# One core, four layers over 8192 tokens: warp taps kept as planes, router applied to x, a third half tile per expert block, and GpSimd multiplying every fourth image's windows

## The diff under test

- **Planes.** The weights `w_hat`, the products and the sums have their three taps as three contiguous planes. They lay side by side before. The sums over taps read contiguous rows, and the last reduction becomes two additions over a pair of images.
- **GpSimd.** Of each group's fourth image GpSimd makes the 32 products, in chunks of four between its other work, into a tile of its own (`w_prod_last`).
- **Router on x.** The logits are the attention weights times (x times the router). The four transposed products `c1_T` and their copy by ScalarE go.
- **Three half tiles.** The last three tiles of each block (`HALVES`) hold 128 rows. The plan sends the first two of them to the two halves of a full tile where the full tiles of the block have not run out.
- **Layer norm.** Two fused VectorE operations per tile, with gamma before the inverse deviation, take the place of three.
- **Order.** All five order strings are new.

```diff
     "vector":
...
     "gpsimd":
-        "gggggggggggggggggggggfggfgggfgggggggggggsgsfsgsggsfggfggggggggfgsgsggsfgsgfgggggggggggfgsggfsgsgsfsggggggggggsgs"
...
+        "gggggggggggggggggmgmmgmmggmmgmgggggfggggggmgfmmgmmggmfmgmgggggfggggggmgfmmgmmggmfmgmsgsggsgsgfggggggmgfmmgmmggmf"
...
-    return P if TFIRST[TBLOCK[n] + 1] - n <= 2 else TILE
+    return P if TFIRST[TBLOCK[n] + 1] - n <= HALVES else TILE
...
+        MP = sb("w_prod_last", IPX * TAP * TAP)
...
+        def shifts(a, par, engine):
+            _, shift = nc.values_load_multi_w_load_instructions(
+                woff[par][0:1, a * PX:(a + 1) * PX], engines=[engine], min_val=0, max_val=(WX - TAP) * WY + WY - TAP,
...
+            return shift
+        def product(to, shift, a, k):
+            return (ap(to, k * NG, [[1, NG], [IPX, TAP], [IPX * TAP, TAP]]),
+                    ap(V, shift + a * IWIN, [[WLEN, NG], [WY, TAP], [1, TAP]]),
+                    ap(H, HY + (a * PX + k) * NG, [[1, NG], [0, TAP], [QPX, TAP]]))
...
-                    for k in range(PX):
-                        if k and k % GI == 0:
-                            yield
-                        win = ap(V, shift[k] + a * IWIN, [[WLEN, NG], [WY, TAP], [1, TAP]])
-                        hy = ap(H, HY + (a * PX + k) * NG * TAP, [[TAP, NG], [0, TAP], [1, TAP]])
-                        out3 = ap(M, k * NG * TAP * TAP, [[TAP * TAP, NG], [TAP, TAP], [1, TAP]])
-                        ins = v.tensor_tensor(out3, win, hy, ALU.mult)
-                    yield from ch.spaced(ins)
-                    col = C[:, (a % 2) * IPX * TAP:(a % 2 + 1) * IPX * TAP]
-                    row = lambda k: ap(M, k, [[TAP, IPX * TAP]])
+                    if a < QI - 1:
...
+                        for k in range(PX):
+                            if k and k % GI == 0:
+                                yield
+                            ins = v.tensor_tensor(*product(M, shift[k], a, k), ALU.mult)
+                        yield from ch.spaced(ins)
+                    else:
+                        dve.wait_ge(E["prod"], q + 1)
+                    Ma = M if a < QI - 1 else MP
+                    col = ap(C, (a % 2) * IPX, [[2 * IPX, TAP], [1, IPX]])
+                    row = lambda k: ap(Ma, k * IPX * TAP, [[IPX, TAP], [1, IPX]])
                     yield from ch.spaced(v.tensor_tensor(col, row(0), row(1), ALU.add))
                     yield from ch.spaced(v.tensor_tensor(col, col, row(2), ALU.add))
                     if a % 2:
...
+                        both = ap(C, 0, [[2 * IPX, TAP], [1, 2 * IPX]])
+                        hx = ap(H, (a - 1) * IPX, [[QPX, TAP], [1, 2 * IPX]])
                         yield from ch.spaced(v.tensor_tensor(both, both, hx, ALU.mult))
+                        yield from ch.spaced(v.tensor_tensor(C[:, 0:2 * IPX], C[:, 0:2 * IPX], C[:, 2 * IPX:4 * IPX], ALU.add))
...
-                            v.tensor_reduce(o, ap(C, b * IPX * TAP, [[GI * NG * TAP, GJ], [NG * TAP, GI], [TAP, NG], [1, TAP]]),
-                                            AX.X, ALU.add).then_inc(E["part"], 1)
...
+                        v.tensor_tensor(o, term(0), term(4 * IPX), ALU.add).then_inc(E["part"], 2)
...
-                    ins = v.tensor_scalar(CB[:, u * D:(u + 1) * D], CB[:, u * D:(u + 1) * D], mv[:, 2 * u:2 * u + 1],
-                                          mv[:, 2 * TT + u:2 * TT + u + 1], ALU.subtract, ALU.mult)
...
+                    ins = v.scalar_tensor_tensor(cu, cu, mv[:, 2 * u:2 * u + 1], GB2[:, 2 * u * D:(2 * u + 1) * D],
+                                                 ALU.subtract, ALU.mult)
...
+            def multiply(q):
+                par, a = q % 2, QI - 1
+                yield
+                pool.wait_ge(s_win[a], 16 * NG * (q + 1))
+                pool.wait_ge(s_off[par], 8 * (q - par) + 16)
+                pool.wait_ge(E["hat"], 2 * q + 2)
+                after(pool, E["part"], QI * q)
+                shift = shifts(a, par, mybir.EngineType.Pool)
+                for k in range(PX):
+                    if k and k % (GI // 2) == 0:
+                        yield
+                    ins = gp.tensor_tensor(*product(MP, shift[k], a, k), ALU.mult)
+                ins.then_inc(E["prod"], 1)
...
+                s.copy(XR[:, :], A1[:, QT:QT + TT * EXP]).then_inc(E["a_xr"], 1)
...
-                act.wait_ge(E["a_cp"], q + 1)
-                s.copy(C1T[:, :], A1[:, :]).then_inc(E["a_cT"], 1)
...
+                for u in range(TT):
+                    for d in range(NDB):
+                        last = te.matmul(A1[:, QT + u * EXP:QT + (u + 1) * EXP], XTA[:, d * QT + u * P:d * QT + (u + 1) * P],
+                                         router[:, d * EXP:(d + 1) * EXP], start=(d == 0), stop=(d == NDB - 1))
...
-                for d in range(NDB):
-                    for u in range(TT):
-                        last = te.matmul(A1[:, d * QT + u * P:d * QT + (u + 1) * P], X[:, u * D + d * P:u * D + (d + 1) * P],
-                                         ET[:, u * P:(u + 1) * P], start=True, stop=True)
...
+                for u in range(TT):
+                    last = te.matmul(A1[:, u * EXP:(u + 1) * EXP], ET[:, u * P:(u + 1) * P], XR[:, u * EXP:(u + 1) * EXP],
+                                     start=True, stop=True)
```

More of the change, by code:

```diff
@@ L57 @@
 VIRT = 2 * EXP
+HALVES = EXP - 1
 XLO, YLO = -WX, -WY
@@ L113 @@
[L113 to L117, removed]
@@ new lines @@
+        "wawawfafafawwwaaaaaaaaafffaarffffffwwwwwfwwwcwwwfwwfafwffawwwwawawawfwfawawawfafwfawawaaafffaaaaaaaafpapappppppp"
+        "pppfpfpfppffwwwwwfwwwcwwwfafafwwffawawawwfwwwawawfawawawawfafawfwaaffaaaafaaaaaffffffewwwwwwfwcwwwwfwwfafwffeaww"
+        "wwawawawwfawawafawawafafawfwaaaffaafaeaaaaapppfpppppppfpfpfppppffwwwwwfwecwwwwfwfafwwffawewwawawafwwwwfawawafafw"
+        "fawawaawaaaffaaafeaaaaaffffffewwwfwwwwwcwwwwwfafafwffwwaweawawwwwfwwfawabfafwfawawbaaarfffaaaaaaaaefaaafffffwwww"
+        "fwwwwcwweawfafwwfwffawawawwfwwwwfeawawfafwfawawawaaaaaaaafffaaaaapfpppppbfpfbfepbppbpffpppppwfwbwwwewwcawawwbwww"
@@ new lines @@
+        "awfawfafeffwlawflawlalfawawawfafabfwfffabawfawawawfawfawrfaaaafflwfwwwwwwwceawawflfwflfflawwlawawfwwflwwawawfbfa"
+        "fbaffbawfebawfaaawawfawflfawlalalwaaffaaawwbwwfwwlbwwecwlfwfwfaffawwlawflawlalwfbwbfawfawfffawawarawfleaaawfawaw"
+        "awfafafwawaaaaffwwlwlwlwlwfwwbwbebflfbfcfbwwaflalflwwflawawabwlfwfwfwawffawafawfelawawaaawawflfalfalwlawaffaaaaa"
+        "ppppppppppppepfpwpwpwwlwwbwbarcawwwelwlawwflaflfafwfwwbawlbefbawbflblalflfafwawawffaawlawfawawfbawawawaaaafafflf"
+        "fwwwwwwflcelblwlbwrwawawwwfawfawfafflwwwwawawawfelaflalalaawwawawbawbfbfafabawaaaaalfffbfllllfefwfbwwlwwwffwwwlc"
@@ new lines @@
+        "wwwwffwfwflfflwlwlbwbwfarawwefwawawfafwfffwlwwaaafaaaaaflllleaaaaaaaawawaawfwfwfbbbbfflblflflflffwwwwewfwfawwfba"
+        "lcfwfwfawawffawwlwwwfawawlflalwlfefafwawawwaaawffawawawawawbawbaclfaraapwpwpwpwwelpwlplwlfpfpfpffpwpwpwpwlbpabpb"
+        "pabflelblflwwwawlawabwwflfwfweaffaaaaaaaflflwlwlwefwfwfffwawlawawawawawwlawlflalawaawcwwwblbfrfefwffwwlwlflblbwb"
+        "wblfbwwflfafwafffbaaaffffbwlfflblelrawawfawawawawaacwwawawawwlbawfbfbfafbawlblelfflawawawaafwwlwwfbfwfffwlwlflal"
+        "awwfwlaaawwewwwflfafaaaaaaawlfflclwlwbwfbfarfawfawfawwawelawawawawaawwwlwlfflwlwfawbablbwbfwfwfbaaafflelllwwwawa"
@@ new lines @@
+        "wafawlbfacawfafawlfwwwwwffawawawalalawlelbfbfarfafwffawaapwpwpwfpwpwplpfpwpwpwpwpppwplelplwlwfwfwfwffwwlbebfbwbb"
+        "lflwlwlcwwlbawawlfwefawfawawwwwwfflwlwlwlffefwfwfaaaaaalaallalalaaaawawawawaawffwlfwbwbfrfwfelffalalwlwwwlwawawa"
+        "wwwbflbcbfbawawfbfafweawffbbabawraawwawawaaaalflflflfffaaaaawwwwlfwwbfbwlbwlblblfefcfffwwwawwlbfawwfwawawalwlwlw"
+        "lawlfawefafwffawawawaawlafafawafafafwwlaflalwlafaawwbfbwrcwlwwefwfwwalalfblfblbfwbafbawawfwwlwawawawaflelalalaaf"
+        "wfwwwwbwlffaaaawawawwwaaaaappppppfflfpfpfpfwpwpwpwpwlpflelplpbfbwrwwfwfwfffwcfwwwlfewfffwlwlwlwlfbfbwebwblbwwwww"
@@ new lines @@
+        "wwflflflflfblewlwwwcwwwwlelalwlawwwwawawawwwlwwawawalawalalalaaaaaeablbaraaaaafflllflbflbfabfffabwlfbwfawawawwfw"
+        "bfwfffweawacbabawralalalawwlffwfwfwbfbwbwlbwawaaabaaaaaalalfflelfwwlbfwfwfffwwwlwwlwlwlfawawflaaaeflffffwlawlawl"
+        "alawbfbafaraafwfcflwwwawawelawlalalawawawawaaflbbbbwwbwawlalelwlwwwwwawawlawwbawawawawawawclaawawawawlawlelalawb"
+        "awbawaraappppppppppppppfpplflelllffffffflbbebfbblffllllbffelffffffllllfefffffflffllllfffblbreffwwwlwlwlwlwwwwbwb"
+        "lbfbfbfwfwfwlwwbwwwwwewlwlblwlbwrwwwaalaaabbwbelblblwlawawawbawlawawwaawwwwllellaalaffaaaaafaaaflffffflflllfffaf"
@@ new lines @@
+        "falebabaarllllaaaaaaaalbbbbffbfffellllblaaaaafaaaaaalllllbebaralaaallallaaaaaaaelababafbaabaabaflelalalapppppppp"
+        "lpppppbpfpfpffflfefflflfllffefffflffllllflfbbfrffffaallflelbfbbaabablfblfffflflllbbaraaaeaaaalllllbbabaablbaaaaa"
+        "aaallellblaalaaallllalaaaeaaabablrllllaaaaabababaabaalblplplppppppppepppppplblllllelllblblrelblblblelbbllbelllll"
```

(121 more changed lines are left out.)

113 lines of the change are left out of this document (22 added, 91 removed).

## What the kernel has to compute

```python
xp = c * gx - s * gy + dx; yp = s * gx + c * gy + dy           # L0 cond: rigid warp of each image
out = gather(iy0, ix0) * (wy0 * wx0) + gather(iy0, ix1) * (wy0 * wx1) \
    + gather(iy1, ix0) * (wy1 * wx0) + gather(iy1, ix1) * (wy1 * wx1)
x = x + ffn0(out)                                              # quantised weights and activations
p = softmax(where(mask, scores[:, None, :], -1e30), -1)        # L1 cond
pooled = einsum('bjl,bld->bjd', p, hidden) / cnt[..., None]
logits = pooled @ wr + br                                      # L1 ffn: router, 4 experts, best 2
topk_vals, topk_idx = top_k(logits, 2); gates = softmax(topk_vals)
y = gelu(xf @ w1[e] + b1[e]) @ w2[e] + b2[e]                   # of the chosen experts
x = x + (gates * (y_sel - c_sel + c_sum)).sum(1)
adapted = hidden + relu(hidden @ w1l + b1l) @ w2l + b2l        # L2 cond, weights by language
x = x + fourier_ffn((adapted - mean) * rsqrt(var + eps) * gamma + beta)
x = x + ffn3(x @ W[cat] + b[cat])
```

## The kernel as it stood

| | |
|---|---|
| median of three runs | 2787.69 us |
| profiled execution, its own time | 2781.92 us |
| its span | 2780.1 us |
| TensorE matmuls busy | 2194.7 us (79%) |
| VectorE busy | 1941.4 us (70%) |
| ScalarE busy | 1703.2 us (61%) |
| GpSimd busy | 976.7 us (35%) |
| mean granted TensorE clock | 0.899 |
| VectorE share of the chain that ended last | 30% |
| TensorE share of that chain | 29% |
| VectorE, contiguous product of 128x768 (line 841) | 956 ns each, 64 of them |
| VectorE, the layer norm's product with gamma (line 1083) | 691 ns each, 32 of them |

### One profiled run, no edit

One profiled execution on the slowest core, in us unless ns is written; L12 is line 12 of the kernel. 1 busy time (PEld: TensorE's weight loads), 2 busy tenths in 40 slices (PEclk: granted clock), 3 DMA queues, 4 the chain that ended last, 5 costly groups with the idle time before them and its releaser, 6 DMA issues.

```text
span 2780.1 us, 51201 instructions
## 1 busy us (share of the span) xinstructions
PE 2194.7 (79%) x12308; PEld 1683.0 (61%) x12308; DVE 1941.4 (70%) x7924; ACT 1703.2 (61%) x2791; POOL 976.7 (35%) x1092
## 2 busy tenths in 40 slices
PE   4003498885988588888988888889888889999976
PEld 2002276763766466676676666767666668788753
DVE  3447666778877777877887878888887876543443
ACT  0013355565777566675767777777767767775652
POOL 0124333434433443445443344344444430310110
PEclk9555599996999799999999999999999999999986
DMA  4542334435344355444444454545455445545431
GB/s 155 220 139 64 102 111 126 122 104 153 94 145 115 119 148 149 132 134 139 135 149 127 139 147 134 166 141 161 137 143 156 143 134 159 171 148 171 145 114 55
DMA packets 293876, 378.58 MB, mean 136 GB/s; under 512 B 127138, under 2 KB 236615, under 8 KB 278604
## 3 DMA queue, kind: packets, MB, share of 16 engines
q1 hardware_dynamic: 262576, 299.64, 35.6%
q0 software_dynamic: 28672, 68.21, 8.7%
q10 hardware_dynamic: 2332, 7.47, 0.7%
HBM read 292.53 MB, written 74.24 MB: 132 GB/s over the span
## 4 chain that ended last, share of the span: by engine, by line
DVE 30%; PE 29%; issue 13%; ACT 6%; DVEq 6%; DMA 5%; SPq 5%; POOL 1%; another core or an unknown queue 0%; ACTq 0%; POOLq 0%
PE bank L1521 9%; DVE w_prod L832 9%; PE bank L1537 8%; DVEq L823 5%; DMA w_win<-in_windows,w_idx 3%; PE bank L1415 2%; DVE front_tile_stats L884 2%; PE bank L1421 2%; PE bank L1403 2%; SPq L678 2%; DVE w_cols L836 2%; DVE hidden_front L880 2%; DVE w_cols L837 1%; DVE hidden_back L1116 1%; PE bank L1591 1%
## 5 line engine op out<-in xcount | busy, mean ns | idle before, releaser
L1159 POOL DMA_INDIRECT w_win<-in_windows,w_idx x512 | 518.6, 1013 | 706.2 <-DMA w_win<-in_windows,w_idx 505.5
L832 DVE TENSOR_TENSOR w_prod<-w_win,w_hat 128x36 f32<-128x36 f32 x4096 | 522.9, 195 | 284.8 <-issue 275.5
L1537 PE MATMUL bank<-moe_w,moe_hidden_T 128*128 x2688 | 672.8, 392 | 25.3 <-DVE moe_y L1032 19.6
L1521 PE MATMUL bank<-moe_xT,moe_w_tile 128*128 128x256 f32 (+1 forms) x3008 | 670.0, 367 | 8.3 <-ACT moe_xT L1318 8.0
L1521 PEld LDWEIGHTS bank<-moe_xT,moe_w_tile 128*128 128x128 f32 x3008 | 533.2, 196 | 87.2 <-ACT moe_xT L1318 12.6
L1537 PEld LDWEIGHTS bank<-moe_w,moe_hidden_T 128*128 128x128 f32 x2688 | 499.6, 195 | 114.4 <-issue 50.3
L1335 ACT ACTIVATE moe_hidden_T<-bank,moe_b 128x256 f32<-128x256 f32 (+1 forms) x752 | 296.1, 447 | 193.3 <-PE bank L1521 154.8
L1335 ACT ACT_TABLE_LOAD x145 | 186.0, 1283 | 77.6 <-PE bank L1521 72.0
L1179 POOL DMA_INDIRECT moe_in_sorted<-c,rows x128 | 134.7, 1052 | 243.9 <-issue 86.8
L1193 POOL DMA_INDIRECT moe_y_back<-moe_out_sorted,rows_back x128 | 126.6, 989 | 262.2 <-DVE rows_back L1042 107.0
L1415 PE MATMUL bank<-L_w_ternary,q1T_front 128*128 128x512 fp8e4 x256 | 87.7, 428 | 99.7 <-DVE hidden_front L880 87.5
(11 more groups left out here) (257 smaller groups left out, 4028.1 us busy)
## 6 DMA issues: line engine op xcount, KB each, us to landing
moe_w_tile<-in_moe_w SPq DMA_DIRECT2D x94, 1024.0 KB
L_cond_W<-in_L_cond_W SPq DMA_DIRECT2D x128, 256.0 KB
adapters<-in_adapter SPq DMA_DIRECT2D x128, 192.5 KB
moe_x<-moe_in_sorted SPq DMA_DIRECT2D x74, 256.0 KB
moe_out_sorted<-moe_y SPq DMA_DIRECT2D x74, 256.0 KB
gamma_beta<-in_gamma_beta SPq DMA_DIRECT2D x128, 128.0 KB
w_win<-in_windows,w_idx POOLq DMA_INDIRECT x512
moe_in_sorted<-moe_w_tile SPq DMA_DIRECT2D x8, 1024.0 KB, 12.5
```

Of the source, the lines that this page charges most:

```text
L832: ins = v.tensor_tensor(out3, win, hy, ALU.mult)
L1159: gp.indirect_dma_start(out=V[:, g_ * WLEN:(g_ + 1) * WLEN], out_offset=None, in_=t["windows"], in_offset=bass.IndirectOffsetOnAxis(ap=idx ...
L1521: last = te.matmul((H0, H1)[r % 2][:, (f % FPU) * TILE:(f % FPU) * TILE + width(n)], W1[n % 3][:, d * F + f * P:d * F + (f + 1) * P], XT[: ...
L1537: last = te.matmul(Y[:, u * D:(u + 1) * D], hT[:, (f % (2 * FPU)) * TILE + u * P:(f % (2 * FPU)) * TILE + (u + 1) * P], ap(moe2, weight + ...
```

## A guess before measuring

The prediction took TensorE and VectorE together as the bound, with TensorE bounding after the change: 2788 minus TensorE's 110 us, counted nearly in full with little of VectorE's surplus, gives about 2680 us, range 2590 to 2780 us.

## Measured

Run time went down by 3.0%.

The kernel after takes 2701.8 us against 2787.66 us, medians of ten runs each: a ratio of 0.9697 with a 95% interval of 0.9677 to 0.9718, 86 us less. Later runs were made on chips where the kernel before took 2791 to 2802 us, so they are compared by their ratios to it.

The account below looks back on a forecast made before the run.

Parts of the forecast that it names:

- a cut on one engine alone is stopped by the other: Mid-run, TensorE and VectorE both nearly full: the time follows both, so cutting one alone would be stopped by the other.
- TensorE's 110 us: TensorE's narrowed tiles and dropped transposed products: about 110 us less, mostly where it is 80 to 95% full.
- VectorE's surplus: VectorE's cut of 250 us against TensorE's 110 us: little of the surplus counted, since TensorE then bounds.
- The transposed products: Router on TensorE: 8 matmuls a group at 0.147 us dropped, 38 us for 32 groups.
- The half tiles: Expert tiles on TensorE: a narrowed tile saves 7.4 us, 74 us for ten blocks.
- VectorE's relief: VectorE's small products, sums over taps and layer norm: 250 us less in all.
- The products, with their issue: Warp on VectorE: 0.195 us a product with issue, so 1024 fewer take away 200 us.
- The sums: Sums over taps on VectorE: at some 550 ns, an estimate, the two give back about 33 us.
- The layer norm: Layer norm on VectorE: gives about 20 us.
- GpSimd's price: Small products on GpSimd: 0.3 to 0.4 us for one, 10 to 13 us a group.
- its gaps: GpSimd's waits of 1 us for each gather to land: chunks of four products fill them, so most is hidden.
- The rival of 2830 us: GpSimd products at 0.7 us or more: inverse roots some 15 us a group late, GpSimd bounds; slower given 0.09.

Follow-up runs that it names:

- run 40: Not a label: the kernel before without the fourth image's 32 products took 40 us less, a ratio of 0.9857.
- run 15: Not a label: the kernel before with the third half tile alone took 15 us less, a ratio of 0.9947.

## Looking back

### Why the time was forecast well and its reason was not

**The main cause.** Of the 86 us the largest part came from the 1024 small products of every fourth image leaving VectorE. With them back on VectorE in the kernel after, it took 1.8% more, 51 us; with them left out of the kernel before, under its own order strings and with TensorE's work unchanged, it took 1.4% less, 40 us. VectorE's work held TensorE up: TensorE's waits that end with VectorE rose by 56 us in the first run and fell by 27 us in the second. Both engines had looked about as full (239.5 and 235.6 us busy of 300 in the middle of the run), and VectorE also lost 275.5 us over the run to issue at these products, which no busy share shows.

This does not make VectorE the one engine that sets the time. With the products left out of the kernel before, VectorE had 188 us less of busy time and issue and the run 40 us, about a fifth; with the third half tile alone TensorE had 49 us less of busy time and the run 15 us, nearly a third; in the kernel after, 180 us put back on VectorE cost 51, and 52 us put back on TensorE, with two half tiles again, cost some 7. The forecast's remark that a cut on one engine alone is stopped by the other is borne out for both. The products paid most because their cut was the largest.

**The step that failed: counting TensorE's 110 us nearly in full, and little of VectorE's surplus, on the ground that TensorE then bounds.** The forecast of 2680 us was 2788 minus TensorE's cut, and 2702 came out, inside the range of 2590 to 2780. But TensorE's cut was worth little. The third half tile alone took 49 us of busy time from TensorE in the kernel before and 15 us from the time; put back to two in the kernel after, where VectorE was relieved, it cost some 7 us, within the noise. The transposed products put back as idle work took 39.1 us and cost nothing. Most of what TensorE did less, it waited more: with the half tile alone it idled 636.0 us against 585.4. Its waits for VectorE's hidden rows, for example, stayed or grew:

```profile
PE bank L1425 <- DVE hidden_front L884: 87.4, 39, 8.0
PE bank L1425 <- DVE hidden_back L1126: 32.5, 23, 4.1
```

These lines of the view of waits (us in all, times, longest) are from the kernel before with the half tile alone. In the kernel before they were 87.5 and 24.9 us. All its rows added up, 16 of the 51 us went to waits that end with VectorE, 17 to ScalarE and 14 to issue, so the cut was not lost to VectorE alone. That the whole change took 76 us from TensorE's busy time and 80 us from the span was a coincidence of sums, and that the forecast came within 22 us was luck.

**TensorE's cut itself** was put at 110 us and measured at 76. The rows that changed, by line and shape over the whole span, in the kernel before and then in the kernel after:

```profile
L1537 PE MATMUL bank<-moe_w,moe_hidden_T 128*128 x2688 | 672.8, 392 | 25.3 <-DVE moe_y L1032 19.6 <-ACT moe_hidden_T L1335 3.9 <-issue 0.4
L1521 PE MATMUL bank<-moe_xT,moe_w_tile 128*128 128x256 f32 x2368 | 581.7, 390 | 4.7 <-ACT moe_xT L1318 4.5
L1521 PE MATMUL bank<-moe_xT,moe_w_tile 128*128 128x128 f32 x640 | 88.3, 282 | 3.6 <-ACT moe_xT L1318 3.4
...
L1476 PE MATMUL bank<-xT_front,x_front 128*128 128x128 f32 x256 | 38.5, 298 | 3.8 <-ACT xT_front L1290 3.8
...
L1483 PE MATMUL bank<-router,c_T 128*128 128x4 f32 x256 | 33.3, 253 | 4.3 <-issue 2.7 <-ACT c_T L1293 1.6
```

```profile
L1576 PE MATMUL bank<-moe_w,moe_hidden_T 128*128 x2528 | 646.4, 397 | 28.5 <-DVE moe_y L1057 16.1 <-ACT moe_hidden_T L1377 6.4 <-issue 5.5
L1560 PE MATMUL bank<-moe_xT,moe_w_tile 128*128 128x256 f32 x2048 | 509.6, 394 | 2.5 <-ACT moe_xT L1360 2.4
L1560 PE MATMUL bank<-moe_xT,moe_w_tile 128*128 128x128 f32 x960 | 134.3, 285 | 1.9 <-ACT moe_xT L1360 1.9
...
L1507 PE MATMUL bank<-router,xT_front 128*128 128x4 f32 x256 | 36.2, 265 | 0.0
...
L1522 PE MATMUL bank<-x_router,xT_front 128*128 128x4 f32 x128 | 19.9, 261 | 0.5 <-ACT xT_front L1333 0.5
```

The transposed products took 38.5 us with them, as forecast. The router's small products take 56.1 us where the old ones took 33.3, 23 us more, which the forecast had left out. The half tiles, put at 74 us, took away 52: at the old price of a product it would be 74, but the expert products that stayed took longer, 0.256 us busy apiece for 0.250 in the second product, 22 us in all. The mean granted clock was 0.884 against 0.899. That the clock is the reason is not shown by a run made for it; with the products back on VectorE, TensorE took 2133.3 us for the same 12000 products at 0.876, against 2118.7 at 0.884.

**VectorE's relief, put at 250 us, was smaller, and part of it was given back.** The products, with their issue, went from 798.4 to 658.8 us: 140 us and not 200, for each that stayed cost 214 ns with its issue where it had cost 195 (the row's own mean rose from 195 to 231 ns). The sums gave 30 us as forecast (301.2 to 271.1). The layer norm, put at 20 us, gave nothing (80.7 to 81.1 us). And VectorE now waits for GpSimd. From the view of waits of the kernel after:

```profile
DVE front_tile_stats L907 <- POOL front_tile_stats L1242: 55.7, 24, 9.3
DVE w_cols L854 <- POOL w_prod_last L1203: 54.0, 17, 18.7
...
DVE c_adapter L1109 <- POOL mean_var L1242: 16.0, 12, 3.7
DVE front_stats L890 <- POOL front_stats L1242: 15.0, 8, 4.8
```

That is 141 us, where the kernel before had 13.3, in two such rows of 9.2 and 4.1. Three of the four rows are waits for the inverse roots, which stand behind products in GpSimd's order; the forecast had roots come late only if a product cost GpSimd 0.7 us. The first group's quantised rows started at 210.0 us, at 192.6 in the kernel before.

**The planes** were forecast as a gain of 33 us in the sums. They gave it, and lost it in the products. With the taps side by side again the kernel took 0.9652 of the time before, against 0.9697 with planes.

**GpSimd's price was judged rightly, its gaps were not.** A product was put at 0.3 to 0.4 us and took 303 ns, 0.36 us with issue ((273.4 + 95.0) / 1024). Its waits for gathers to land, which the forecast wanted to fill, fell only from 505.5 to 438.1 us, 67 of the products' 368 us, so most did not go into these gaps. GpSimd was busy for 47% of the span and did not become the bound. The rival of 2830 us did not come.

**Left open.** The products (40 to 51 us) and the half tiles (7 to 15 us) explain 47 to 66 us of the 86. The other 20 to 40 lie in what was not tried alone: ScalarE's shorter work, the dropped copy in the router's chain, the layer norm's new sequence, and the new order strings. It was not tried either whether order strings made for it would let a half tile alone pay more.

### What to carry to other kernels

When two engines look equally full, count issue time and waits with busy time, and expect most of a cut on either one to turn into waiting (here a fifth to a third was paid out, and less on TensorE once VectorE was relieved). Equal falls in an engine's work and in the span prove nothing: take the part away alone. A layout that makes a few large operations contiguous must be charged for the thousands of small ones that write and read it.

### What the runs showed of the hardware

A long addition on GpSimd can hold up two-input operations of VectorE. From the timeline of the kernel after (start, us, what):

```profile
1511.58 0.89 DVE L1103 SCALAR_TENSOR_TENSOR c_adapter<-c_adapter,mean_var,gamma_beta 128x256 f32<-128x256 f32 x2
...
1511.76 1.87 POOL L1203 TENSOR_TENSOR w_prod_last<-w_win,w_hat 128x36 f32<-128x36 f32 x4 [7.88 <-issue]
...
1514.68 1.26 POOL L1262 TENSOR_TENSOR x_back<-x_back,freq_bias_rows 128x512 f32<-128x512 f32 x1
1514.79 1.83 DVE L1109 SCALAR_TENSOR_TENSOR c_adapter<-c_adapter,mean_var,gamma_beta 128x256 f32<-128x256 f32 x2 [0.16 <-POOL mean_var L1242]
```

These are two pairs of VectorE operations of one shape: the first takes 0.89 us and the second 1.83 us, beside GpSimd's long addition. The second pair waits for the inverse root, and the addition comes right behind the root. In 25 of the 32 groups the two overlap by 0.29 to 1.18 us, and the pair took 0.67 to 0.70 us more than the overlap, up to 1.86 us in all; six of the other seven pairs took 0.87 to 0.94 us. So the pair hardly moved on while the addition ran. This is why the layer norm gained nothing: its second pairs were busy for 49.7 us, where 32 at 0.88 us would take 28 (an estimate). The first pair ran beside GpSimd's small products and was not slowed; these four products took 1.87 us there, where four take 1.2 at their mean, though what held them up is not shown. The Trainium skill, "GPSIMD Engine Reference", section "Specifications", says that GpSimd shares its SBUF interfaces with VectorE, with contention for VectorE instructions of two SBUF inputs; the trace agrees beside the long addition, with 1.83 against 0.89 us.

The distance between the taps costs both engines: a product of 36 elements took 202 ns on VectorE and 272 ns on GpSimd with the taps side by side, 231 and 303 ns with the taps in planes. The Trainium skill, "GPSIMD Engine Reference", section "Performance pitfalls for Q7 kernels", gives 50% more per element for reads with a step of over 8 bytes; here a whole small product on GpSimd, one of whose two inputs is read that way in the planes, rose by 11%.
